# The Householder step: c from an argument of its own, beta and the two column products from one operation over four planes

**Profile.** The page is one execution under the profiler, slowest core; times in us unless marked ns, Lnnn a source line. Parts: engine busy times, 40 slices in busy tenths (PEclk is TensorE's granted clock), DMA queues, the critical chain, the costliest instruction groups (busy, mean ns, idle before and its releaser), DMA issues.

```text
span 446.7 us, 6580 instructions; the slowest of 8 cores (444.4 to 446.7 us)
## 1 busy us (share of the span) xinstructions
PE 246.0 (55%) x1026; PEld 194.6 (44%) x1026; DVE 417.5 (93%) x3317; ACT 163.3 (37%) x744; POOL 89.5 (20%) x169
## 2 busy tenths in 40 slices
PE   3345555555554344444232332369787675488994
PEld 1234334444442233323222222227676575477883
DVE  5999999999999999999999999999889999995986
ACT  2343343443444344333323233265435332005435
POOL 5222222222222222222322232200000000010222
PEclk9999999999999999999999999996778996599999
DMA  6500000000000000000000000000000000000001
GB/s 181 138 2 0 1 2 0 1 1 1 1 1 2 1 1 1 0 1 1 1 2 1 1 1 1 1 1 0 1 1 0 2 1 0 1 1 1 1 1 48
DMA packets 5151, 4.50 MB, mean 10 GB/s; under 512 B 466, under 2 KB 4084, under 8 KB 5108
## 3 DMA queue, kind: packets, MB, share of 16 engines
q1 hardware_dynamic: 5108, 4.08, 3.5%
HBM read 3.56 MB, written 0.52 MB: 9 GB/s over the span
## 4 chain that ended last, share of the span: by engine, by line
DVE 75%; PE 11%; POOL 6%; issue 4%; ACT 3%; POOLq 0%; DVEq 0%; ACTq 0%
DVE xrow L915 7%; DVE hc L891 6%; DVE junk_v L908 6%; POOL norm L461 5%; DVE hc L906 4%; DVE BQ L846 4%; PE bank L603 4%; DVE BQ L850 4%; DVE zt L874 3%; DVE hc L900 3%; ACT junk_a L305 3%; DVE terms L1126 2%; DVE dxs L881 2%; DVE upd L912 2%; DVE polys L1131 2%
## 5 line engine op out<-in xcount | busy, mean ns | idle before, releaser
L570 PE MATMUL bank<-BQ,prod 128*128 128x127 f32 (+62 forms) x252 | 86.9, 442 | 154.2 <-DVE zt L874 154.2
L570 PEld LDWEIGHTS bank<-BQ,prod 128*128 128x128 f32 x252 | 63.1, 311 | 182.6 <-DVE zt L874 181.5
L461 POOL TENSOR_TENSOR norm<-sumsq,half_col 128x1 f32<-128x1 f32 x126 | 72.6, 576 | 206.6 <-ACT junk_a L305 112.1
L307 ACT ACTIVATE junk_t<-xrow 128x126 f32<-128x126 f32 (+62 forms) x126 | 31.2, 247 | 79.0 <-DVE xrow L915 78.9
L603 PE MATMUL bank<-hid,WihT 128*128 128x128 f32 (+3 forms) x144 | 44.1, 469 | 10.8 <-DVE hid L991 9.8
L305 ACT ACTIVATE junk_a<-xrow 128x127 f32<-128x127 f32 (+62 forms) x63 | 17.8, 283 | 81.0 <-DVE xrow L915 79.9
L603 PEld LDWEIGHTS bank<-hid,WihT 128*128 128x128 f32 x144 | 32.7, 252 | 19.3 <-DVE hid L991 11.3
L341 ACT ACTIVATE gates<-bank,b_col 128x128 f32<-128x128 f32 (+3 forms) x72 | 27.2, 426 | 27.6 <-PE bank L610 21.2
L850 DVE SCALAR_TENSOR_TENSOR BQ<-xrow,upd,BQ 128x127 f32<-128x127 f32 (+62 forms) x126 | 35.3, 280 | 0.0
L915 DVE SCALAR_TENSOR_TENSOR xrow<-xrow,hc,bank 128x127 f32<-128x127 f32 (+62 forms) x126 | 35.3, 280 | 0.0
L846 DVE SCALAR_TENSOR_TENSOR BQ<-xrow,upd,BQ 128x127 f32<-128x127 f32 (+62 forms) x126 | 35.2, 279 | 0.0
(11 more groups left out here) (411 smaller groups left out, 696.5 us busy)
## 6 DMA issues: line engine op xcount, KB each, us to landing
xs<-in_x SPq DMA_DIRECT2D x2, 256.0 KB, 3.6
out<-wnat SPq DMA_DIRECT2D x4, 128.0 KB, 2.0
W_sb<-in_L_gnn_W SPq DMA_DIRECT2D x1, 192.0 KB, 2.8
Wqkv_sb<-in_L_gnn_Wqkv SPq DMA_DIRECT2D x1, 192.0 KB, 3.1
Wg_sb<-in_L_gnn_Wg SPq DMA_DIRECT2D x2, 64.0 KB
W_sb<-in_L_gnn_W SPq DMA_DIRECT2D x2, 64.0 KB, 2.8
adj_sb<-in_adj SPq DMA_DIRECT2D x1, 64.0 KB, 1.8
Wo_sb<-in_L_gnn_Wo SPq DMA_DIRECT2D x1, 64.0 KB, 2.9
```

The source lines that it names most:

```text
L307: act.activation(junk_t[:, q + 1:N], xrow[k % 2][:, q + 1:N], ACT.Square, accum_out=tail[:, :])
L461: pool.tensor_tensor(norm2[:, :], sumsq4[:, :], half_col[:, :], ALU.pow).then_inc(norm_done, 1)
L570: pe.matmul(bank_y[k % 2][:, q:N], prod[:, z:z + 1].broadcast_to([N, N]), BQ[:, 0, q:N], start=True, stop=True)\
```

**Timings so far.**

- time, median of 3 runs: 448.1 us (447.66 to 449.04)
- the profiled execution: 448.78 us
- its span on the slowest core: 446.7 us (all cores 444.4 to 446.7)
- VectorE busy: 417.5 us, 93%
- TensorE busy: 246.0 us, 55%
- ScalarE busy: 163.3 us, 37%
- GpSimd busy: 89.5 us, 20%
- share of VectorE in the chain that ended last: 75%
- mean granted TensorE clock of the eight cores: 0.952 to 0.964

**Reference program.**

```python
x = _layernorm(x + _L0_gnn_ref(x, adj, ...))   # two graph convolutions, then LSTMs over windows of 1 to 4
x = _layernorm(x + _L1_gnn_ref(x, adj, ...))   # spectral layer, below
x = _layernorm(x + _L2_gnn_ref(x, W, adj, bias))
x = _layernorm(x + _L3_gnn_ref(x, adj, Wqkv, Wo))  # causal attention
...
def _L1_gnn_ref(features, A, W1, b1, W2, b2):
    deg = jnp.sum(A, axis=0) + jnp.sum(A, axis=1) - jnp.diagonal(A)
    d_inv_sqrt = jnp.where(deg > 0, jax.lax.rsqrt(deg), 0.0)
    L = jnp.diag(deg) - A
    L_norm = d_inv_sqrt[:, None] * L * d_inv_sqrt[None, :]
    _, U = jnp.linalg.eigh(L_norm)
    agg = jnp.einsum('mn,bnd->bmd', U.T, features)
    h = jax.nn.relu(agg @ W1 + b1)
    out = h @ W2 + b2
    return jnp.einsum('nm,bmd->bnd', U, out)
```

**Modification.** The matrices B and Q (now negated, `NQ`), the two buffers of x and two planes of ones lie side by side in one tile, so that four scalars of column q form one strided operand. `turned` multiplies the four by the sign; one operation then adds norm times `turned` to the four sums, which gives minus beta, the product of B and that of NQ. The pivot is updated from the norm directly. Signs are carried through to the places that read Q. The sum behind the pivot is taken in 7 steps alone, and its result is used near the end. beta is copied out, negated, after the multiplication by y.

```diff
-        BQ = sbuf("BQ", [N, 2, N])
-        xrow = [sbuf(f"xrow{i}", [N, N]) for i in range(2)]
+        planes = sbuf("planes", [N, 6, N])
+        xrow, Bm, NQ = [planes[:, 1, :], planes[:, 4, :]], planes[:, 2, :], planes[:, 3, :]
+        four_planes = (slice(0, 4), slice(2, 6))
+        at_beta, at_x, at_B, at_Q = (0, 3), (1, 2), (2, 0), (3, 1)
...
-        prod, upd = sbuf("prod", [N, 3]), sbuf("upd", [N, 2])
+        prods, upd = [sbuf(f"prods{i}", [N, 5]) for i in range(2)], sbuf("upd", [N, 2])
...
-        at_most, half_turned, flipped, minus_bv, minus_c, step_y, beta_big = (hc[:, i:i + 1] for i in range(7))
...
-        diff = hc[:, 8:10]
+        not_negative, c, step_y, beta_big = (hc[:, i:i + 1] for i in range(4))
+        bv = sbuf("bv", [N, 1])[:, :]
+        turned, reflected = hc[:, 4:8], [hc[:, 8:12], hc[:, 12:16]]
...
-        tail, sumsq4, sumsq, norm2 = (sbuf(n, [N, 1]) for n in ("tail", "sumsq4", "sumsq", "norm2"))
+        sumsq4, norm2 = (sbuf(n, [N, 1]) for n in ("sumsq4", "norm2"))
+        tails, kept = sbuf("tails", [N, 7]), sbuf("kept", [N, 7])
...
             for k in range(NSTEP):
                 q = k + 1
-                act.wait_ge(x_ready, k + 1)
+                sums = prods[k % 2]
                 if q < SUMS_ON_VECTOR:
+                    act.wait_ge(x_ready, k + 1)
                     act.activation(junk_a[:, q:N], xrow[k % 2][:, q:N], ACT.Square, scale=2.0, accum_out=sumsq4[:, :])\
                         .then_inc(sumsq_done, 1)
-                act.activation(junk_t[:, q + 1:N], xrow[k % 2][:, q + 1:N], ACT.Square, accum_out=tail[:, :])
+                if q % CUT == CUT - 1:
+                    act.wait_ge(x_ready, k + 1)
+                    act.activation(junk_t[:, q + 1:N], xrow[k % 2][:, q + 1:N], ACT.Square,
+                                   accum_out=tails[:, q // CUT:q // CUT + 1]).then_inc(tails_set, 1)
                 act.wait_ge(sumsq_done, k + 1)
-                act.activation(sumsq[:, :], sumsq4[:, :], ACT.Copy, scale=0.25).then_inc(tail_and_sum_set, 1)
+                act.activation(sums[:, at_x[k % 2]:at_x[k % 2] + 1], sumsq4[:, :], ACT.Copy, scale=0.25).then_inc(sum_set, 1)
                 if k % RESCALE == RESCALE - 1:
                     act.wait_ge(w_ready, k + 1)
-                    act.activation(prod[:, 1:2], prod[:, 2:3], ACT.Copy, scale=inv_gam[:, k:k + 1]).then_inc(prod_set, 1)
+                    act.activation(sums[:, at_Q[k % 2]:at_Q[k % 2] + 1], sums[:, 4:5], ACT.Copy, scale=inv_gam[:, k:k + 1])\
+                        .then_inc(prod_set, 1)
                     act.wait_ge(beta_set, k // RESCALE + 1)
                     act.activation(inv_gam[:, k + 1:k + 2], beta_big, ACT.Copy, scale=gam_rep[:, k:k + 1])\
                         .then_inc(gamma_set, 1)
...
             for k in range(NSTEP):
                 q = k + 1
-                z = 2 if k % RESCALE == RESCALE - 1 else 1
+                z = 4 if k % RESCALE == RESCALE - 1 else at_Q[k % 2]
                 pe.wait_ge(w_ready, k + 1)
-                pe.matmul(bank_y[k % 2][:, q:N], prod[:, z:z + 1].broadcast_to([N, N]), BQ[:, 0, q:N], start=True, stop=True)\
+                pe.matmul(bank_y[k % 2][:, q:N], prods[k % 2][:, z:z + 1].broadcast_to([N, N]), Bm[:, q:N], start=True, stop=True)\
                     .then_inc(y_done, 1)
...
-            Bm, Q = BQ[:, 0, :], BQ[:, 1, :]
-            step(v.tensor_copy(Q, ident[:, :]))
+            step(v.tensor_scalar(NQ, ident[:, :], -1.0, None, ALU.mult))
...
+            for i in range(2):
+                v.memset(prods[i][:, at_beta[i]:at_beta[i] + 1], 0.0)
+                v.memset(planes[:, 5 * i, :], 1.0)
...
                 rescale = k % RESCALE == RESCALE - 1
                 gamma = gam_rep[:, k:k + 1]
                 beta = beta_big if rescale else inv_gam[:, k + 1:k + 2]
-                z = 2 if rescale else 1
+                column = lambda a, at: a[:, at[k % 2]:at[k % 2] + 1]
+                sums, images, w = prods[k % 2], reflected[k % 2], planes[:, four_planes[k % 2], q]
                 if k > 0:
-                    at_Q = update_Q(before, k - 1)
+                    at_NQ = update_Q(before, k - 1)
                 if q >= SUMS_ON_VECTOR:
                     v.wait_ge(x_ready, k + 1)
                     v.scalar_tensor_tensor(AU[:, q:N], x_q, 4.0, x_q, ALU.mult, ALU.mult, accum_out=sumsq4[:, :])\
                         .then_inc(sumsq_done, 1)
                 if k > 0:
                     update_B(before, k - 1)
-                    v.wait_ge(hh_own, at_Q)
+                    v.wait_ge(hh_own, at_NQ)
                 else:
                     v.wait_ge(x_ready, 1)
-                v.scalar_tensor_tensor(zt[:, q:N], Q[:, q:N], gamma if rescale else 1.0, x_q, ALU.mult, ALU.mult,
-                                       accum_out=prod[:, z:z + 1]).then_inc(w_ready, 1)
+                z = sums[:, 4:5] if rescale else column(sums, at_Q)
+                v.scalar_tensor_tensor(zt[:, q:N], NQ[:, q:N], gamma if rescale else 1.0, x_q, ALU.mult, ALU.mult, accum_out=z)                    .then_inc(w_ready, 1)
                 if k > 0 and k % RESCALE == 0:
                     v.wait_ge(gamma_set, k // RESCALE)
-                at_g = own(v.scalar_tensor_tensor(at_most, inv_gam[:, k:k + 1], -ZERO, pivot, ALU.mult, ALU.is_gt))
+                at_sign = own(v.scalar_tensor_tensor(not_negative, inv_gam[:, k:k + 1], -ZERO, pivot, ALU.mult, ALU.is_le))
                 if k > 0:
                     v.wait_ge(B_updated, k)
-                own(v.scalar_tensor_tensor(dxs[:, q:N], Bm[:, q:N], 1.0, x_q, ALU.mult, ALU.mult, accum_out=prod[:, 0:1]))
-                v.wait_ge(hh_own, at_g)
-                at_half = own(v.scalar_tensor_tensor(half_turned, at_most, -0.5, pivot, ALU.add, ALU.mult))
-                v.wait_ge(tail_and_sum_set, k + 1)
-                at_signs = own(v.scalar_tensor_tensor(flipped, tail[:, :], NONE, at_most, ALU.is_le, ALU.not_equal))
+                own(v.scalar_tensor_tensor(dxs[:, q:N], Bm[:, q:N], 1.0, x_q, ALU.mult, ALU.mult,
+                                           accum_out=column(sums, at_B)))
+                v.wait_ge(hh_own, at_sign)
+                at_turned = own(v.scalar_tensor_tensor(turned, not_negative.broadcast_to([N, 4]), -0.5, w, ALU.add, ALU.mult))
                 if k >= H:
                     done = slice(2 * (k - H), 2 * (k - H) + 2)
                     own(v.reciprocal(gam_rep[:, done], inv_gam[:, done]))
+                v.wait_ge(sum_set, k + 1)
+                if rescale:
+                    v.wait_ge(prod_set, k // RESCALE + 1)
                 v.wait_ge(norm_done, k + 1)
-                v.wait_ge(hh_own, at_half)
-                at_bv = own(v.scalar_tensor_tensor(minus_bv, norm2[:, :], half_turned, sumsq[:, :], ALU.mult, ALU.subtract))
-                v.wait_ge(hh_own, at_signs)
-                ins = v.scalar_tensor_tensor(beta, flipped, -0.5, norm2[:, :], ALU.add, ALU.mult)
-                beta_made = (beta_set, k // RESCALE + 1) if rescale else (hh_own, own_count + 1)
+                v.wait_ge(hh_own, at_turned)
+                at_bv = own(v.scalar_tensor_tensor(bv, norm2[:, :], column(turned, at_x), column(sums, at_x), ALU.mult, ALU.add))
+                own(v.scalar_tensor_tensor(pivot, norm2[:, :], column(turned, at_beta), pivot, ALU.mult, ALU.add))
+                v.wait_ge(hh_own, at_bv)
+                at_c = own(v.reciprocal(c, bv))
+                v.wait_ge(y_done, k + 1)
+                at_images = own(v.scalar_tensor_tensor(images, turned, norm2[:, :], sums[:, 0:4], ALU.mult, ALU.add))
+                v.wait_ge(hh_own, at_c)
+                at_step = own(v.scalar_tensor_tensor(junk_v[:, q:N], y, c, x_q, ALU.mult, ALU.mult, accum_out=step_y))
+                v.wait_ge(hh_own, at_images)
+                ins = v.tensor_scalar(beta, column(images, at_beta), -1.0, None, ALU.mult)
                 if rescale:
                     ins.then_inc(beta_set, 1)
                 else:
-                    own(ins)
-                v.wait_ge(hh_own, at_bv)
-                own(v.reciprocal(minus_c, minus_bv))
-                v.wait_ge(*beta_made)
-                at_pivot = own(v.tensor_tensor(pivot, pivot, beta, ALU.subtract))
-                v.wait_ge(y_done, k + 1)
-                if rescale:
-                    v.wait_ge(prod_set, k // RESCALE + 1)
-                at_diff = own(v.scalar_tensor_tensor(diff, BQ[:, :, q], beta, prod[:, 0:2], ALU.mult, ALU.subtract))
-                v.wait_ge(hh_own, at_pivot)
-                at_step = own(v.scalar_tensor_tensor(junk_v[:, q:N], y, minus_c, x_q, ALU.mult, ALU.mult, accum_out=step_y))
+                    at_inv_gam = own(ins)
                 if k % RESCALE == RESCALE - 2:
+                    v.wait_ge(hh_own, at_inv_gam)
                     own(v.reciprocal(gam_rep[:, k + 1:k + 2], inv_gam[:, k + 1:k + 2]))
-                v.wait_ge(hh_own, at_diff)
```

(41 more changed lines are left out.)

**Effect.** The edit cost 1.9% of the run time.

| | us |
|---|---|
| before, median | 448.41 (447.66 to 449.04) |
| after, median | 457.07 (455.95 to 457.61) |
| ratio | 1.0188, 95% interval 1.0174 to 1.0202 |
| span of the profiled execution, before and after | 446.7 and 455.6 |

The change made the kernel 8.7 us slower. From the profile of the kernel after: the engines' busy time, the chain that ended last by engine, and, from the view of lines, the group of the operation that takes the norm (busy us, mean ns | idle us ahead of it and what ended it).

What follows compares the result with a forecast made beforehand. Each step is bound by a loop of sum of squares, GpSimd's norm, then VectorE to the next x. Gains of 4.7 and 0.8 us against costs of 1.2, 3.9 and 0.4 sum to 0.0: 448.1 us, range 445.2 to 450.9.

Steps and rivals of the forecast that it cites:

- GpSimd's norm hides what is saved ahead of it: Ahead of the norm: savings from L885 on VectorE and the tail sum on ScalarE are hidden by GpSimd, so count nothing.
- bv starts as soon behind the norm as its counterpart did: At the norm's end: norm ends at 102.44 us, L891 starts at 102.47; the sum starts from there, with no term for it.
- The path from bv to the multiplication by y gets 0.06 us shorter: From L891 to L908: 0.53 us becomes 0.47, saving 0.06; with beta's copy, some 95 steps give 4.7 us.
- y, TensorE's row that the operation over four planes waits for, takes some of this back in wide steps, 1.2 us: At the four planes' operation: y ends at 0.33, the slot is at 0.34; wider early steps have y later, costing 1.2 us.
- The reciprocal's wait for the copy of beta costs 0.18 us in 31 steps: At L910 in 31 steps: L915 at +0.54 instead of +0.36; less the 0.06 saved, 0.12 each, 3.9 us.
- The copy of beta fits into the time in which VectorE waits for the accumulator of the multiplication, at 0.01 us: Behind the multiplication: beta's copy goes into the accumulator's wait, so L915 comes at most 0.01 us later.
- Setup and the end cost 0.4 us: Outside the steps: setup (two planes of ones) and the last sign operations cost an estimated 0.4 us.
- The rescaling steps of the second half, where GpSimd hides less, give 0.8 us: In the second half's rescaling steps: GpSimd hides less there, so they may give 0.8 us.
- The strongest way to the slower side: At the four planes' operation: late y eats the 0.06, 31 reciprocals still cost, about 451 us; slower by over 0.3%: 0.28.

**Why the prediction was wrong.**

The forecast was 448.1 us, with a range of 445.2 to 450.9; measured were 457.1. The main cause is what the change did to the waits ahead of `bv`, the first VectorE operation to take GpSimd's norm. Before, its counterpart held the norm's wait itself. The change wrote another wait first, so the norm's went into a separate wait instruction ahead of bv, and in every fourth step, the rescaling one, bv also waited for a product that it doesn't read. With the norm's wait written first and the product's moved to its reader, 6.6 us came back (450.5 in place of 457.1). Over the 126 steps bv then started 10.4 us later behind the norm (79.7 to 90.1 us in sum), which ate the 9.8 us that the shorter path behind it saved. What was left as a loss is mostly the reciprocal in the step ahead of each rescaling one, which there waited for the copy of beta: 6.0 us.

- **GpSimd's norm hides what is saved ahead of it: right.** One VectorE operation and 119 of 126 tail sums on ScalarE were taken out there, VectorE's busy time fell from 417.5 to 407.4 us, and the leg from x to the norm's start nearly stayed (87.6 and 87.0 us in sum).
- **bv starts as soon behind the norm as its counterpart did: wrong, and this is the step that failed.** The prediction started its sum at this operation and took the 0.03 us between the norm's end and it as given, so what the change might do there was put at nothing without a reason. From the norm's start to the operation it was 0.58 us before and 0.66 after in a step of width 89, and 0.63 and 0.81 in the rescaling step behind it; over all 126 steps it was 10.4 us more. With only the order of the waits changed, norm first, the kernel took 452.5 us in place of 457.1; with the product's wait also moved to its reader, 450.5. With the order of two waits exchanged in the kernel before, and nothing else, that kernel took 456.4 us in place of 448.6. That the diff reordered waits could be read; that the build leaves only one on the instruction was not reckoned with.
- **The path from bv to the multiplication by y gets 0.06 us shorter: right, and a little more.** It went from 68.9 to 59.1 us in sum, 0.07 in an ordinary step and 0.11 in a rescaling one (0.57 to 0.46).
- **y, TensorE's row that the operation over four planes waits for, takes some of this back in wide steps, 1.2 us: the mechanism was right, but it was masked.** bv came so late that y mostly stood ready. Once bv was early again, this path grew by 0.9 us with the norm's wait first and by 2.0 with the product's moved as well (59.1 to 60.0 and 61.1).
- **The reciprocal's wait for the copy of beta costs 0.18 us in 31 steps: right.** From the multiplication to the next x these steps took 6.0 us more, 0.19 each. With the reciprocal alone moved to the next step the kernel took 451.8 us, 5.3 less. (The 3.9 us of the sum, 31 times 0.12, is 3.7; this decides nothing.)
- **The copy of beta fits into the time in which VectorE waits for the accumulator of the multiplication, at 0.01 us: nearly.** It was 0.02 a step, 1.8 us in the 95 other steps.
- **Setup and the end cost 0.4 us: nothing ahead of the steps, 0.5 to 1.2 us behind them (from the last x to the end: 159.0 us before, 160.2 after, 159.6 in the kernel with all three points mended).** The first norm starts at 10.60 us in both kernels.
- **The rescaling steps of the second half, where GpSimd hides less, give 0.8 us: wrong, in sign too.** From the norm to bv these 16 steps took 2.2 us more (10.4 to 12.5), and with the norm's wait first and the product's moved still 0.6 more (10.9). bv then starts 0.29 to 0.31 us behind the VectorE operation `turned` whose result it takes, so taking out another operation ahead of it gave nothing.
- **The strongest way to the slower side, y seen a few hundredths late in most steps, at 451 us: not what happened.** The loss had its size and more, but it lay ahead of bv, where the sum had no term.

With all three mended, the norm's wait first, the product's wait at its reader and the reciprocal in the next step, the changed kernel takes 446.5 us, 0.9946 of the kernel before (0.9896 to 0.9996). So the new form of the step is not slower in itself; its small gain was hidden by two waits and a dependency. The three separate gains (4.6, 2.0 and 5.3 us) add to 11.9 where the joint one is 10.6. From the first norm to the last x in the traces they add to 11.3 where the joint one is 10.7. These 0.6 us are what the moved reciprocal costs more between norm and bv once the product's wait is gone (1.8 us in place of 1.2); the rest is within the spread of the runs.

**What to carry to other kernels.**

When the last event ahead of a critical instruction is known, see in the built program which wait stands on the instruction itself: here it was worth 0.05 to 0.07 us a step, 4.6 us in the changed kernel and 7.8 in the kernel before, and a change that adds a wait to that instruction can lose it without adding any work. Give each wait to the first instruction that needs it, not to the first of the group. And a small operation that fills an idle gap stays free only while its input is ready: the reciprocal, behind a copy made in the same gap, cost 0.19 us.

**What the runs showed of the hardware that was not expected.**

A separate wait instruction between the event and the operation it releases costs 0.05 to 0.08 us on VectorE when it is the last to be satisfied (0.58 to 0.66 us from the norm's start with nothing but two waits exchanged), and little when it was satisfied earlier: with the norm's wait on bv, and the waits for the sum of squares and for VectorE's own counter in a separate instruction, it was 0.60, and over the 95 ordinary steps 60.5 us where the kernel before had 59.5. Two such instructions in a row, with the norm's wait in the first, put bv 0.20 to 0.22 us behind the norm's end in 30 of 31 rescaling steps, where one, in the ordinary steps of the same kernel, mostly put it 0.09 to 0.11 behind, and where the norm's wait stood on the operation itself, in the kernel before, it mostly came 0.03 to 0.07 behind. The profile shows these instructions in no row; only the distance from the releaser's end shows them. That this time is spent in the separate instruction is inferred from the exchanged waits; no row shows it.

The Trainium skill, "Perfetto Trace Analysis", section "Per-instruction lifecycle: what the profiler-reported window actually captures", says that the reported window leaves out the time of the semaphore wait. This trace agrees: in the changed kernel, between the norm's end at 104.28 and bv at 104.39 stands nothing on VectorE.
